# The four blocks of an MLP's first product placed two and two, with ScalarE's tables loaded around each pair

**Profiler page.** How to read it: one execution, slowest core, us unless ns; L and a number is a source line. 1 busy time by engine, 2 the same in 40 slices (tenths; PEclk the granted TensorE clock), 3 DMA queues, 4 the chain that set the end, 5 groups by cost and what they waited for, 6 DMA issues and landing times.

```text
span 1183.4 us, 29206 instructions
## 1 busy us (share of the span) xinstructions
PE 966.2 (82%) x10976; PEld 840.6 (71%) x10976; DVE 755.9 (64%) x2901; ACT 614.4 (52%) x1483; POOL 483.8 (41%) x437
## 2 busy tenths in 40 slices
PE   3766787787789988888888878998888888888986
PEld 3655776677678876666766657877777777777775
DVE  7564655554566776677676766566666665557863
ACT  2353445434466776777664445445355455445443
POOL 3263344433454655566452333323243343433320
PEclk8797998989999998999999999999999999999998
DMA  5983344514441354453466446335265323528761
GB/s 145 217 206 72 87 118 100 127 63 98 97 86 51 77 128 106 99 113 93 91 167 141 112 107 153 91 89 146 66 149 108 85 69 81 114 71 196 170 133 46
DMA packets 117547, 132.22 MB, mean 112 GB/s; under 512 B 15760, under 2 KB 103840, under 8 KB 111648
## 3 DMA queue, kind: packets, MB, share of 16 engines
q1 hardware_dynamic: 92608, 107.52, 38.5%
q10 hardware_dynamic: 24800, 22.81, 8.2%
HBM read 91.76 MB, written 38.54 MB: 110 GB/s over the span
## 4 chain that ended last, share of the span: by engine, by line
PE 52%; DVE 19%; ACT 12%; issue 6%; POOL 5%; DMA 4%; SPq 1%; ACTq 0%; DVEq 0%; POOLq 0%
PE ps_s L753 28%; PE ps_d L954 5%; PE ps_b L925 4%; PE ps_b L927 3%; PE ps_a L902 3%; DVE m_neg L1382 3%; ACT parts L1068 3%; PE ps_s L767 3%; DMA q_parts<-parts 3%; PE ps_b L936 3%; DVE t L1282 2%; PE ps_d L964 2%; ACT t L1016 2%; ACT t L1084 2%; ACT L1089 2%
## 5 line engine op out<-in xcount | busy, mean ns | idle before, releaser
L1159 ACT ACTIVATE probs<-ps_b 128x512 f32<-128x512 f32 x384 | 211.8, 596 | 164.2 <-PE ps_b L927 132.2
L1382 DVE TENSOR_REDUCE m_neg<-ps_a 128x4 f32<-128x512 f32 (+1 forms) x256 | 164.3, 683 | 44.8 <-PE ps_a L902 44.7
L925 PE MATMUL ps_b<-stacks 97*128 97x128 bf16 x1024 | 143.4, 230 | 40.9 <-ACT m_rows L1152 40.9
L1518 POOL TENSOR_TENSOR parts<-t,parts 128x512 bf16<-128x512 f32 x72 | 82.9, 1151 | 195.6 <-DVE parts L1292 195.6
L927 PE MATMUL ps_b<-m_rows,select 128*128 128x128 bf16 x1024 | 142.6, 229 | 0.0
L925 PEld LDWEIGHTS ps_b<-stacks 97*128 97x128 bf16 x1024 | 102.5, 103 | 54.8 <-ACT m_rows L1152 51.2
L902 PE MATMUL ps_a<-stacks 97*128 97x128 bf16 (+1 forms) x1280 | 124.3, 236 | 20.8 <-DVE m_neg L1372 15.0
L954 PE MATMUL ps_d<-probs,values 128*32 128x128 f32 x3072 | 131.5, 292 | 0.0
L902 PEld LDWEIGHTS ps_a<-stacks 97*128 97x128 bf16 x1280 | 85.4, 100 | 35.9 <-DVE m_neg L1372 18.8
L927 PEld LDWEIGHTS ps_b<-m_rows,select 128*128 128x128 bf16 x1024 | 105.5, 103 | 0.3
L954 PEld LDWEIGHTS ps_d<-probs,values 128*32 128x32 f32 x3072 | 76.3, 114 | 32.6 <-issue 24.3
(11 more groups left out here) (180 smaller groups left out, 2893.7 us busy)
## 6 DMA issues: line engine op xcount, KB each, us to landing
q_parts<-parts SPq DMA_DIRECT2D x32, 384.0 KB, 3.1
k_parts<-parts SPq DMA_DIRECT2D x32, 384.0 KB, 2.8
stacks<-q_parts SPq DMA_DIRECT2D x32, 384.0 KB
stacks<-k_parts SPq DMA_DIRECT2D x96, 128.0 KB
stacks<-k_parts SPq DMA_DIRECT2D x32, 384.0 KB
stacks<-q_parts SPq DMA_DIRECT2D x32, 256.0 KB
x_in<-x_after ACTq DMA_DIRECT2D x24, 256.0 KB, 9.8
x_tok<-x_after ACTq DMA_DIRECT2D x24, 256.0 KB, 3.0
```

What stands on the lines that cost most here:

```text
L925: nc.tensor.matmul(to, k_stack(i)[0:ROWS, k, (h0 + u) // layer.group, cut], q_stack(i)[0:ROWS, h0 + u, cut], start=True, stop=False)
L1159: nc.scalar.activation(probs[:, (2 * n + f) % 4, :], ps_b[f][:], ACT.Exp, scale=-1.0 if is_masked(n) and f else 1.0).then_inc(*b_out.rise( ...
L1382: nc.vector.tensor_reduce(out=m_neg[:, p, f * (U // 2):(f + 1) * (U // 2)], in_=ps_a[f][:].rearrange("p (h k) -> p h k", h=U // 2), axis=A ...
L1518: nc.gpsimd.tensor_tensor(out=parts[n % 2][0:rows_n, 2, 0:tiles, :], in0=temp(key)[0:rows_n, 0:tiles, :], in1=parts[n % 2][0:rows_n, 1, 0: ...
```

**Starting point.**

| what | value |
|---|---|
| time, median of 3 runs | 1182.06 us (1180.86 to 1186.72) |
| profiled execution, own time | 1185.22 us |
| span of its trace | 1183.4 us |
| TensorE matmul (PE) busy | 966.2 us, 82% |
| VectorE (DVE) busy | 755.9 us, 64% |
| ScalarE (ACT) busy | 614.4 us, 52% |
| GpSimd (POOL) busy | 483.8 us, 41% |
| chain that ended last | PE 52%, DVE 19%, ACT 12%, issue 6%, POOL 5%, DMA 4% |
| mean granted TensorE clock | 0.937 |

**Reference program.**

```python
# L0
y = layer_norm(hidden, ln2_w, ln2_b)
y = jax.nn.gelu(y @ fc_w + fc_b, approximate=True)
y = y @ proj_w + proj_b
return residual + y
# L2
out = rmsnorm(attn_out, postnorm_w)
out = jax.nn.gelu(out @ mlp_w1 + mlp_b1) @ mlp_w2 + mlp_b2
return out + residual
# every layer, ahead of that: softmax(q k' * scale + mask) v, by heads
```

**Change tried.** Blocks 2 and 3 stand two places behind blocks 0 and 1, which is one unit later. The small activations that bring in the gelu table and the exp table stand ahead of and behind each pair.

```diff
@@ spread
         if key[0] == "F" and key[2] > 0:
-            want = placed["F"]
+            want = placed["F"] + (2 if key[2] == 2 else 0)
@@ xattn_program
-        act_spare = sb("act_spare", [128, 2])
+        act_spare = sb("act_spare", [128, 4])
@@ ScalarE's side_step
                     elif kind == "F":
                         c = key[2]
-                        if c == 0:
-                            nc.scalar.activation(act_spare[:, 0:1], minus_half[:, 0:1], ACT.Gelu_apprx_tanh)
+                        if c % 2 == 0:
+                            nc.scalar.activation(act_spare[:, c:c + 1], minus_half[:, 0:1], ACT.Gelu_apprx_tanh)
...
-                        if c == FT // 2 - 1:
-                            nc.scalar.activation(act_spare[:, 1:2], minus_half[:, 0:1], ACT.Exp)
+                        if c % 2 == 1:
+                            nc.scalar.activation(act_spare[:, c:c + 1], minus_half[:, 0:1], ACT.Exp)
```

**Outcome.** Run time went up by 0.65%.

| | time, median | ratio of the runs, 95% interval |
|---|---|---|
| before | 1183.49 us, 14 runs | 1 |
| after | 1189.15 us, 14 runs | 1.0065 (1.0039 to 1.0090) |

The change made the kernel slower by 0.65%, about 7.7 us (0.0065 of 1183 us).

A forecast was written before the change was run, and what follows sets the result against it. Around the blocks, TensorE and the loop TensorE to ScalarE and back were taken to set the pace in turn. A net loss of about 0.9 us in each of 16 iterations gave 1182 + 14 = 1196 us, between 1179 and 1211.

The forecast's parts named there:

- More loads, none removed: On ScalarE: a second gelu and exp load in each of 16 iterations, 32 loads of 1.283 us, 41 us.
- The added exp load holds up what follows it: Behind the second pair: delays evacuations and row maxima 1 to 1.5 us, or its own unit's exp 1.4 us.
- The added gelu load mostly hides behind the pair's first block: Ahead of the second pair: the load runs while TensorE makes the pair's first block, about 1.36 us.
- Inside the blocks ScalarE is released by the matmuls each time: Within the four blocks: ScalarE takes up a block every 1.36 us, so they run at TensorE's pace.
- The sum: Whole kernel: net loss of about 0.9 us in each of 16 iterations, 1182 + 14 = 1196 us.
- The second pair fills waits for the row maxima there, 0.4 us an iteration: In the next unit: the pair fills part of TensorE's wait for the row maxima, a gain of perhaps 0.4 us.
- 0.9 us lost in each of 16 iterations, 14 us: Whole kernel: estimated net loss after exp load costs and the gain from filled waits, taking 1182 to 1196 us.
- The prediction's likeliest case: Whole kernel: slower by over 0.5%, chance 0.68.
- The feared way to the other side: Later unit: pair fills a whole wait of about 2 us, gaining 0.6 us an iteration, 1172 us; faster by over 0.5%: 0.14.

**Why the prediction was right in direction and about twice too large.**

Main cause: the 32 added table loads on ScalarE. Added alone to the kernel before, at the place of the second pair, they made it slower by 2.01% (1.62 to 2.40), some 24 us. With the gelu replaced by Identity, so that nothing is loaded, blocks in pairs (with no other step moved) took 1165.10 us and blocks in one place 1164.55 us; their ratios to the kernel before, 0.9855 and 0.9832, differ by a factor of 1.0023, not distinguished from one. The slower result as measured, 0.65%, is near the sum of two effects of opposite sign: the pairs with their loads, 1.01% when nothing else moved, and a move of another step that came with them and is worth 0.53% the other way when made alone.

- **More loads, none removed: right.** The prediction counted 32 more loads of 1.283 us, 41 us of ScalarE. The trace after has 64 loads around the blocks, each 1283 ns, and ScalarE is busy 42.1 us longer.
- **The added exp load holds up what follows it: right.** In the trace after, behind the second pair, the next evacuation in an eight-place iteration starts 1.40 us after the start of the exp load (284.08 to 285.48), and so does the exp in an L2 iteration (826.59 to 827.99). Behind the first pair TensorE waits 2.15 us for the row maxima, as long as before behind four blocks.
- **The added gelu load mostly hides behind the pair's first block: borne out.** In the eight-place iteration the pair's first gelu started 0.30 us after that block's last matmul had ended (281.77 to 282.07), and a gelu that nothing held up starts 0.10 us after it (275.63 to 275.73): of some 1.4 us, 0.2 us showed. In 13 of the 16 second pairs of that trace the second block was taken up at this 0.10 us again; in the other three it came 0.4 to 2.4 us later than that. Two loads added with no block between them cost 24 us, and with the pair between them 12 us, which fits. The price of each of the two loads was not measured apart.
- **Inside the blocks ScalarE is released by the matmuls each time: not each time.** In the trace before, GpSimd ended one of the waits of the iteration that was read (272.84), and in 12 of the 16 iterations ScalarE took the first block right behind its table load, without a wait. The sum did not use this.
- **The second pair fills waits for the row maxima there, 0.4 us an iteration: not shown.** Without loads that would be 6.4 us gained in all; blocks in pairs came out between 4 us gained and 10 us lost against blocks in one place, and the wait for the row maxima was the same, 27.1 and 26.3 us. Whether the pair fills waits that the loads make stays open.
- **0.9 us lost in each of 16 iterations, 14 us: near, for what it counted.** With the MLP's second product kept in its place, the change cost 12 us (1195.76 us, ratio 1.0101, 1.0064 to 1.0139), 0.75 us an iteration. That 1196 us had been forecast is partly luck, as one of the two terms, the 0.4 us, is not shown.
- **The step that failed: the sum held only blocks and loads.** One line of the schedule places `M`, the MLP's second product, two places behind the last block. Moving that block therefore moved the first half of `M` in iterations 6 and 7, from place 4 to place 5. Alone, that move made the kernel 0.53% faster (0.20 to 0.87), 6 us: TensorE's wait ahead of the product fell from 1.90 to 0.17 us, and its matmuls no longer ran in part at half clock. Twelve less 6 is 6 us; 7.7 us were measured, about half of the 14 us forecast. The prediction's likeliest case, slower by over 0.5%, was met only just: the interval of the loss is 0.39 to 0.90%.

The feared way to the other side, in which the pair fills a whole wait and the kernel gets faster, did not come about: with their loads the pairs lost 12 us, and without loads they gained nothing that can be measured.

The Trainium skill, "ScalarE: Activation LUTs", section "Rules for kernel authors", advises to group transcendentals by table set and do all of one set before switching. The runs agree: splitting one group of gelus in two with loads around each cost 1.01%.

**What to carry to other kernels.**

A table load on a half-busy engine is not free: ScalarE was busy 52% of the time, and the loads still cost about half of their own length (32 loads, 41 us long, 20 us of the time), and TensorE's wait for the row maxima, which ScalarE writes, was 40.9 us with them and 26.3 us without. Splitting a group of activations that needs its own table should therefore win more than the loads it adds cost, and a run with a function that needs no load tells in advance what the split itself is worth. When a schedule places one step relative to another, print both schedules and compare all steps: here the step that came along unasked was worth about half of the one that was meant.

**What the runs showed of the hardware.**

Where two table loads of different sets were added with nothing between them, they took 2.91 us to the next useful activation, with the small activations behind them (833.02 to 835.93). A load began 0.02 us after the gelu ahead of it ended (274.20 and 0.84 us in the trace before, load at 275.06). The Trainium skill, "ScalarE: Activation LUTs", section "What ACT_TABLE_LOAD costs", gives about 1283 ns for the load and a drain of about 1380 ns with it, 2.66 us for a switch. The 1283 ns agree; no such drain shows here, where a switch took about 1.4 us (275.06 to 276.46 in the trace before, with the small activation).

In the kernel before, TensorE's granted clock fell from 2.4 to 1.2 GHz while it was at work on the second product, about 0.9 us after a wait of 1.90 us had ended (matmuls 0.12 us apart at 285.09, 0.21 us apart at 286.07). In the 2.57 us before, it had been busy 0.63 us. In the next iteration it fell about 0.5 us after the same wait. There a wait cost more than its own length: the stretch behind it was paid at half clock too. It does not follow each time. With the blocks in pairs, nothing loaded and the second product in its old place, TensorE waited 1.90 us at the same point of iteration 7, and the clock stayed at 2.4 GHz behind it (timeline, then windows: span, busy us of each engine, granted clock, DMA share, GB/s):

```profile
304.61 0.36 PE L753 MATMUL ps_s<-w_big_hi,hid_hi 128*128 128x256 f32 x1 [1.90 <-DVE t L1282]
```

```profile
304.61:309.00 4.39, 4.39 (x54) 4.18 (x58) 0.93 (x4) 0.91 (x2) 3.48 (x3) 1.00 0.37 112
```
